# A graph-attention layer with residual and normalization: hints for the loops' jumps, and an opening in another order

## The chip, the cores and the metric

One core of one Trainium2 chip. Times are microseconds of device time of the whole program, the median of several runs; lower is better. Before the change: 731.92 us, the median of 3 runs (731.53 to 733.56).

## What is computed

x is 8192 x 64 (fp32), adj is 8192 x 8192 (int32, zeros and ones), W is 64 x 64, a is 128 x 1.

```python
h = x @ W
f1, f2 = h @ a[:64, 0], h @ a[64:, 0]
e = leaky_relu(f1[:, None] + f2[None, :], 0.01)
e = where(adj > 0, e, -1e12)
h_prime = softmax(e, axis=1) @ h
y = x + elu(h_prime)
out = (y - mean(y)) / sqrt(var(y) + 1e-5)      # per row
```

## The kernel before

The attention matrix is never formed with exponentials of its own. For an edge with f1 + f2 positive the weight is a product of a factor of the row and a factor of the column, and for a negative one it is another such product. So each column block of h is multiplied beforehand by two sets of column factors (q, kind 0 and kind 1), split into a high and a low half-precision part (`weigh`, lines 228 to 239, into `parts`), and TensorE multiplies them with two matrices of zeros and ones: the edges with a positive sum (`pos8`) and those with a negative one (`neg8`). The row factors (`ab`) come in at the end.

The rows are taken in S = 8 super-blocks of 1,024 rows, the columns in CH = 8 chunks of 1,024, each of D = 4 pairs of 128-column blocks; a super-block so has ND = 32 pairs (index d). The five engines run their own programs, tied by semaphores.

- SP (lines 312 to 347) loads W twice, a, x (2 MB) and the rows of x for the residual, in this order.
- GpSimd (349 to 416) makes the identity, issues the adjacency loads (`load`, 360 to 367; two halves of 512 KB in SBUF for each chunk, cast from int32 to bytes on the way; 8 chunks fit), takes the maximum of f2 over all partitions (379), weighs the chunks 1 to 7 of kind 1 during the first super-block (387 to 389), each ahead of one chunk's load for the next super-block, and finishes the rows of the super-block before (`aggregate` and what follows, 393 to 411). A load for the next super-block waits until the chunk was turned by TensorE and looked at by VectorE (362 to 364).
- ScalarE (418 to 520) takes over half of TensorE's opening products, forms q and `ab` by exponentials, then for each pair two `sign`s of 1,024 columns (448), up to four pairs ahead, and empties half of the accumulators at the seam between super-blocks (`take_low`).
- VectorE (522 to 773) takes the other half of the opening products, adds up h by quarters (`quarter`, 536 to 539, at four places in the opening), scales q (567), weighs chunk 0 of both kinds (570, 571) and the chunks 1 to 7 of kind 0 during the first super-block (653 to 655). For each pair it forms `pos` (581), looks at the marks (621) and forms `neg` (587); at the seam it empties the other half of the accumulators (`take_high`, 590 to 602), after the second pair of the new super-block.
- TensorE (775 to 867) transposes x (801), multiplies with W and a (808), spreads f1 over the partitions (780), then for each pair: product with `pos`, transposition of the pair after next (`turn`, 817 to 825, line 823), product with `neg` (line 838). At pairs 2 and 4 it also spreads the next super-block's f1.

TensorE's loop covers the super-blocks 0 to 6 and the last is written out behind it (865 to 867); VectorE's covers 1 to 6 (`over_supers`, 221 to 226), ScalarE's two at a time (500). At the head of a super-block TensorE waits until VectorE and ScalarE have emptied the accumulators (835, 836):

```python
if d == 0 and c == 0:
    hold(pe, free, s * AB + b + 1)
```

After TensorE's end VectorE alone finishes the last super-block and the checks of the inputs' range.

Of the kernel before, what the change touches and what calls it, by code (L numbers as in the profile page):

```python
# [7 lines left out]
P = 128  # L8
ALU = mybir.AluOpType
ACT = mybir.ActivationFunctionType  # L10
AX_X = mybir.AxisListType.X
# [21 lines left out]
def gat_layer(nc, x, adj, W, a, out):  # L33
# [21 lines left out]
    with ExitStack() as ctx:  # L55
# [27 lines left out]
        stat = sb("stat", [P, 1], F32)  # L83
        bound = sb("bound", [P, 5], F32)
# [33 lines left out]
        wide = sums  # L118
# [10 lines left out]
        stat_ready, fmax_ready, shift_ready = sem("stat_ready"), sem("fmax_ready"), sem("shift_ready")  # L129
# [91 lines left out]
        def over_supers(eng, one):  # L221

            one(0, True, False)
            with eng.Fori(1, S - 1) as s:
                one(s, False, False)
            one(S - 1, False, True)

        def weigh(e, link, kind, c):

            blocks = slice(B * c, B * c + B)  # L230
            w = q[:, kind, blocks].rearrange("p (t o) -> p t o", o=1).to_broadcast([P, B, F1])
            high, low = parts[:, blocks, kind, 0:F1], parts[:, blocks, kind, F1:GC]
            if e is nc.gpsimd:
                e.tensor_tensor(wide[:, kind], h[:, blocks], w, ALU.mult)  # L234
                link(e.tensor_tensor(high, h[:, blocks], w, ALU.mult))
            else:
                link(e.tensor_tensor(wide[:, kind], h[:, blocks], w, ALU.mult))  # L237
                link(e.tensor_copy(high, wide[:, kind]))
            return e.tensor_tensor(low, wide[:, kind], high, ALU.subtract)  # L239
# [73 lines left out]
        def _(sp):  # L313
# [5 lines left out]

            sp.dma_start(w_in[0:F, :], W).then_inc(w_loaded, 16)  # L320
# [3 lines left out]
            sp.dma_start(x_all.rearrange("p g e f -> p g (e f)"), x.rearrange("(g p e) f -> p g (e f)", p=P, e=HALF)) \  # L324
                .then_inc(x_loaded, 16)
# [24 lines left out]
        def _(pool):  # L350
# [27 lines left out]
            pool.wait_ge(stat_ready, 1)  # L378
            nc.gpsimd.partition_all_reduce(fmax[:, 0:1], stat[:], P, RMAX).then_inc(fmax_ready, 1)
# [39 lines left out]
        def _(act):  # L419
# [14 lines left out]
            act.wait_ge(z_ready, 1)  # L434
            nc.scalar.activation(ab[:, :, :, 0], z[:], ACT.Exp).then_inc(ab_ready, 1)
# [39 lines left out]
            def one(s, side, first, last):  # L475
                for c in range(CH):
                    if first:
# [4 lines left out]
                    for i in range(D):  # L482
                        d = c * D + i
                        if d == 0:
# [436 lines left out]
```

## Time and profile before

| | |
|---|---|
| median of 3 runs | 731.92 us (731.53 to 733.56) |
| the profiled execution | 730.87 us, its span 728.7 us |
| mean granted TensorE clock | 0.949 of full speed |
| TensorE products, busy | 630.5 us, 87% |
| VectorE | 605.4 us, 83% |
| ScalarE | 568.8 us, 78% |
| GpSimd | 236.5 us, 32% |
| moved by DMA | 75.20 MB into or out of SBUF; 272.66 MB read from HBM |

The span runs from the first to the last instruction of one profiled execution. A busy time is a mean over stages that have different limits. In the rows below a line shows start or duration in microseconds, the engine, the line of the kernel, the operation, what it writes and reads, and in square brackets the idle time of the engine ahead of it with what ended it; "issue" there means that the profile shows nothing that the engine waited for.

### The profile page before, as it was taken

What the parts mean: (1) busy time and instruction counts of PE and PEld (TensorE: products, weight loads), DVE (VectorE), ACT (ScalarE), POOL (GpSimd) and SP (SyncE); (2) the same over time, 40 slices, a digit from 0 to 9 for tenths busy, and PEclk for the clock granted to TensorE, in tenths of its full rate; (3) what the DMA queues carried; (4) which work ended last, traced back from release to release, by engine and by line L of the source; (5) the groups of instructions that cost most, each with busy time, mean ns of one, the idle gap of its engine ahead of it and who ended that gap; (6) DMA issues with size and microseconds to landing.
All of it is one profiled execution on the core that took longest, in us unless ns stands there. A gap on an engine that the chain in (4) does not pass through costs nothing.

```text
span 728.7 us, 26078 instructions
## 1 busy us (share of the span) xinstructions
PE 630.5 (87%) x10467; PEld 624.3 (86%) x10467; DVE 605.4 (83%) x1031; ACT 568.8 (78%) x596; POOL 236.5 (32%) x322
## 2 busy tenths in 40 slices
PE   4488888699978999699988999699996999899970
PEld 4488787699978999699988999699996999899970
DVE  2899996589985999689984999579994899888986
ACT  2497786779967999679967899679967999699920
POOL 5153542423334234423234234422244233321110
PEclk9889999899998999999998999899998999999995
DMA  8999999999999999999999999999999999993000
GB/s 169 105 107 106 107 108 107 108 108 108 107 128 108 107 108 123 112 108 108 107 128 107 108 108 111 123 107 108 108 127 108 107 107 108 127 106 35 2 31 16
DMA packets 74418, 75.20 MB, mean 103 GB/s; under 512 B 2624, under 2 KB 74304, under 8 KB 74304
## 3 DMA queue, kind: packets, MB, share of 16 engines
q0 software_dynamic: 67584, 67.12, 97.7%
q1 hardware_dynamic: 4816, 4.49, 2.0%
q8 instruction: 100, 1.64, 0.8%
q10 hardware_dynamic: 1904, 1.84, 0.8%
q14 instruction: 14, 0.11, 0.0%
HBM read 272.66 MB, written 2.10 MB: 377 GB/s over the span
## 4 chain that ended last, share of the span: by engine, by line
PE 74%; DVE 12%; issue 9%; ACT 2%; DMA 1%; POOL 1%; DVEq 0%; SPq 0%; ACTq 0%; POOLq 0%
PE acc L838 57%; PE turned L823 15%; DVE edges L587 2%; DVE edges L581 2%; ACT signs L448 2%; PE turned L780 2%; DVE seen L621 1%; DMA edges<-in_x_dram 1%; PE acc L801 1%; DVE f1row L532 1%; DVE sums L237 1%; DVE sums L532 1%; DVE sums L602 1%; PE acc L808 0%; DVE hcol L538 0%
## 5 line engine op out<-in xcount | busy, mean ns | idle before, releaser
L448 ACT ACTIVATE signs<-f1row,f2huge 128x1024 fp8e4<-128x1024 f32 x512 | 542.5, 1141 | 47.6 <-DVE edges L581 46.9
L838 PE MATMUL acc<-parts,edges 128*128 128x130 f16 x8192 | 524.1, 223 | 53.3 <-issue 37.4
L838 PEld LDWEIGHTS acc<-parts,edges 128*128 128x128 fp8e5 x8192 | 489.2, 99 | 55.7 <-issue 55.4
L581 DVE TENSOR_TENSOR edges<-turned,signs 128x512 int32<-128x512 int32 x256 | 175.0, 684 | 91.5 <-PE turned L823 86.7
L621 DVE TENSOR_TENSOR seen<-seen,marks 128x512 int32<-128x512 int32 x256 | 206.9, 808 | 0.0
L367 POOL DMA_DIRECT2D marks<-in_adj_dram x128 | 97.4, 764 | 318.3 <-DVE seen L621 246.3
L587 DVE TENSOR_TENSOR edges<-turned,edges 128x512 int32<-128x512 int32 x256 | 174.2, 681 | 0.0
L823 PE MATMUL turned<-ident,marks 128*128 128x128 bf16 x2048 | 160.1, 222 | 9.1 <-DVE f1row L532 5.2
L823 PEld LDWEIGHTS turned<-ident,marks 128*128 128x128 bf16 x2048 | 128.3, 100 | 12.1 <-issue 8.4
L421 ACT COPY raw<-acc 128x390 f32<-128x390 f32 (+1 forms) x24 | 9.2, 456 | 59.4 <-PE acc L838 59.4
L245 POOL TENSOR_TENSOR sums<-raw 128x520 f32<-128x520 f32 x7 | 7.8, 1113 | 31.5 <-DVE sums L602 31.5
L285 POOL TENSOR_TENSOR tiny<-tiny 128x8 f32<-128x8 f32 x21 | 6.5, 309 | 35.4 <-DVE tiny L280 34.3
L469 ACT ACTIVATE sums<-sums 128x512 f32<-128x512 f32 x8 | 5.0, 630 | 15.2 <-DVE sums L262 15.2
L532 DVE COPY f1row<-turned 128x512 f32 (+1 forms) x14 | 9.6, 689 | 7.3 <-PE turned L780 7.3
L780 PE MATMUL turned<-ident,f1col 128*128 128x128 f32 x112 | 15.6, 282 | 0.1
L234 POOL TENSOR_TENSOR sums<-h,q 128x520 f32<-128x520 f32 x7 | 8.9, 1268 | 19.7 <-issue 19.7
L247 POOL TENSOR_TENSOR sums<-sums,ab 128x520 f32<-128x520 f32 x14 | 14.5, 1056 | 0.5
L780 PEld LDWEIGHTS turned<-ident,f1col 128*128 128x128 f32 x112 | 13.6, 190 | 0.3 <-issue 0.3
L258 POOL TENSOR_TENSOR sums<-sums,tiny 128x512 f32<-128x512 f32 x7 | 10.2, 1457 | 8.2 <-DVE tiny L612 8.1
L405 POOL TENSOR_TENSOR xin<-xin,sums 128x512 f32<-128x512 f32 x7 | 8.4, 1196 | 11.0 <-DVE sums L263 10.9
L407 POOL TENSOR_TENSOR xin<-xin,sums 128x512 f32<-128x512 f32 x7 | 10.7, 1525 | 0.5
L239 POOL TENSOR_TENSOR parts<-sums,parts 128x520 f16<-128x520 f32 x7 | 9.7, 1379 | 0.5
(115 smaller groups left out, 214.2 us busy)
## 6 DMA issues: line engine op xcount, KB each, us to landing
marks<-in_adj_dram POOLq DMA_DIRECT2D x128, 512.0 KB, 37.1
edges<-in_x_dram SPq DMA_DIRECT2D x1, 2048.0 KB, 8.5
xin<-in_x_dram SPq DMA_DIRECT2D x8, 256.0 KB, 9.0
out_dram<-dev ACTq DMA_DIRECT2D x7, 256.0 KB, 9.2
out_dram<-dev SPq DMA_DIRECT2D x1, 256.0 KB, 2.1
w_in<-in_L_gnn_W_dram SPq DMA_DIRECT2D x2, 16.0 KB, 2.1
a_in<-in_L_gnn_a_dram SPq DMA_DIRECT2D x1, 0.5 KB, 2.4
```

Of the source, the lines that this page charges most:

```text
L247: last = e.tensor_tensor(sums[:, kind], sums[:, kind], ab[:, kind, bass.ds(s * T, T)].to_broadcast([P, T, F1]), ALU.mult)
L258: return e.tensor_tensor(num, num, recip.to_broadcast([P, T, F]), ALU.mult)
L367: nc.gpsimd.dma_start(marks4[:, c, rows], adj_halves[s, c, half]).then_inc(adj_loaded[c][half], 16)
L407: nc.gpsimd.tensor_tensor(xin[:], xin[:], below, ALU.add).then_inc(y_ready, 1)
L448: nc.scalar.activation(signs8[:, d % 4, :, c], f1row[:, side], ACT.Relu, bias=f2huge[:, 2 * d + c:2 * d + c + 1], scale=HUGE, saturate=Fal ...
L532: return nc.vector.tensor_copy(dst, src)
L581: nc.vector.tensor_tensor(pos32[:, d % 4], turned32[:, d % 2], signs32[:, d % 4], ALU.bitwise_and) \
L587: nc.vector.tensor_tensor(neg32[:, d % 4], turned32[:, d % 2], pos32[:, d % 4], ALU.bitwise_xor) \
L621: nc.vector.tensor_tensor(seen[:], seen[:], marks32[:, c, i], ALU.bitwise_or).then_inc(seen_made, 1)
L780: last = nc.tensor.matmul(bank[:, P * i:P * i + P], col[:, i:i + 1].to_broadcast([P, P]), ident[:], start=True, stop=True)
L823: last = nc.tensor.transpose(turned[:, d % 2, P * k:P * k + P], words[:, d // D % CH, k, pairs_of(d % D)], ident16[:])
L838: last = nc.tensor.matmul(at(kind, k), made[:, d % 4, P * k:P * k + P, c], parts[:, t, kind], start=(d == 0 and c == 0 and k == k0), stop= ...
```

## The change

- The three loops over super-blocks (TensorE, ScalarE, VectorE) are written with `hint_back_edge=True`: at the head of each pass the engine is told that the loop's closing branch will jump back.
- The maximum of f2 over the partitions goes from GpSimd to TensorE and VectorE: TensorE transposes the 128 partial maxima into one row, VectorE takes their maximum, TensorE spreads it over the partitions by a product with one column, between the two halves of f1's spread.
- VectorE weighs only blocks 0 and 1 of kind 0 before the first pair, and the other six of chunk 0 within the first pair, after `neg` and ahead of the look. Chunk 0 of kind 1 goes to GpSimd.
- The four sums of h leave the opening and follow the third pair of the chunks 0 to 3 in the first super-block.
- GpSimd weighs all eight chunks of kind 1 first, and only then issues the loads for the second super-block.
- SP loads x ahead of W and a. ScalarE forms `ab` after the second pair's signs, and each chunk's squares after its signs.

```diff
         def over_supers(eng, one):
             one(0, True, False)
-            with eng.Fori(1, S - 1) as s:
+            with nc.Fori(1, S - 1, engines=[eng.engine], hint_back_edge=True) as s:
...
-        def weigh(e, link, kind, c):
+        def weigh(e, link, kind, t0, t1):
-            blocks = slice(B * c, B * c + B)
+            blocks = slice(t0, t1)
+            wide = sums[:, kind, 0:t1 - t0]
...
+            sp.dma_start(x_all..., x...).then_inc(x_loaded, 16)
             sp.dma_start(w_in[0:F, :], W).then_inc(w_loaded, 16)
...
-            sp.dma_start(x_all..., x...).then_inc(x_loaded, 16)
...
-            pool.wait_ge(stat_ready, 1)
-            nc.gpsimd.partition_all_reduce(fmax[:, 0:1], stat[:], P, RMAX).then_inc(fmax_ready, 1)
             pool.wait_ge(q_scaled, 1)
+            for c in range(CH):
+                if c:
+                    pool.wait_ge(parts_ready[1], c)
+                weigh(nc.gpsimd, link, 1, B * c, B * c + B).then_inc(parts_ready[1], 1)
             for s in range(S):
                 for c in range(CH):
-                    if s == 0 and c + 1 < CH:
-                        pool.wait_ge(parts_ready[1], c + 1)
-                        weigh(nc.gpsimd, link, 1, c + 1).then_inc(parts_ready[1], 1)
...
-            act.wait_ge(z_ready, 1)
-            nc.scalar.activation(ab[:, :, :, 0], z[:], ACT.Exp).then_inc(ab_ready, 1)
...
+                        sign(s, side, d)
+                        if d == 0 and not last:
+                            next_f1(s)
+                        if d == 1 and first:
+                            act.wait_ge(z_ready, 1)
+                            nc.scalar.activation(ab[:, :, :, 0], z[:], ACT.Exp).then_inc(ab_ready, 1)
...
-            with act.Fori(0, S // 2 - 1) as u:
+            with nc.Fori(0, S // 2 - 1, engines=[act.engine], hint_back_edge=True) as u:
...
-                if product in (("h", 6), ("h", 10)):
-                    quarter(product[1] // 4 - 1)
...
                     dve.wait_ge(f12c_ready, 1)
+                    dve.wait_ge(stat_turned, 1)
+                    nc.vector.reduce_max(top[:], f1wide[0:1, 1, 0:P], AX_X).then_inc(top_ready, 1)
...
-            quarter(2)
-            dve.wait_ge(fmax_ready, 1)
+            dve.wait_ge(top_spread, 1)
+            copy(fmax[:, 0:1], f1wide[:, 1, P:P + 1]).then_inc(top_taken, 1)
...
-            quarter(3)
             dve.wait_ge(q_ready, 1)
             nc.vector.tensor_scalar(q[:], q[:], SCALE, None, ALU.mult).then_inc(q_scaled, 1)
...
-            for kind in range(2):
-                weigh(nc.vector, link, kind, 0).then_inc(parts_ready[kind], 1)
+            weigh(nc.vector, link, 0, 0, 2).then_inc(parts_ready[0], 1)
...
                         with_sign(s, d)
-                        look(s, c, i)
-                        without_sign(s, d)
+                        if d == 0 and first:
+                            without_sign(s, d)
+                            dve.wait_ge(parts_ready[0], 1)
+                            weigh(nc.vector, link, 0, 2, B).then_inc(parts_ready[0], 1)
+                            look(s, c, i)
+                        else:
+                            look(s, c, i)
+                            without_sign(s, d)
...
+                        if i == 2 and first and c < 4:
+                            quarter(c)
...
                     pe.wait_ge(f12c_ready, 1)
+                    if g == 0:
+                        pe.wait_ge(stat_ready, 1)
+                        nc.tensor.transpose(f1wide[0:1, 1, 0:P], stat[:], ident[:]).then_inc(stat_turned, 1)
+                    else:
+                        pe.wait_ge(top_ready, 1)
+                        nc.tensor.matmul(f1wide[:, 1, P:P + 1], top[:].to_broadcast([1, P]), ident[0:1, 0:1],
+                                         start=True, stop=True).then_inc(top_spread, 1)
...
             turn(0, 0)
+            pe.wait_ge(top_taken, 3)
             turn(0, 1)
...
                     if d % D == 0:
-                        for kind in range(2):
-                            pe.wait_ge(parts_ready[kind], d // D + 1)
+                        pe.wait_ge(parts_ready[0], d // D + min(d, 1) + 1)
+                        pe.wait_ge(parts_ready[1], d // D + 1)
+                    if d == 1:
+                        pe.wait_ge(parts_ready[0], 2)
...
-            with pe.Fori(0, S - 1) as s:
+            with nc.Fori(0, S - 1, engines=[pe.engine], hint_back_edge=True) as s:
```

## Rows read from the trace of the kernel before

**Rows 1.** TensorE's waits from 131 us on: in total, times, longest.

```profile
PE acc L838 <- issue: 35.7, 6, 6.3
...
PE acc L838 <- DVE sums L602: 2.0, 1, 2.0
```

**Rows 2.** Timeline at a jump back (third super-block) and at the last super-block: start, us.

```profile
216.34 0.34 DVE L602 TENSOR_TENSOR sums<-sums,acc 128x195 f32<-128x195 f32 x1
...
220.14 1.89 PE L838 MATMUL acc<-parts,edges 128*128 128x130 f16 x16 [5.46 <-issue]
...
632.14 1.55 PE L838 MATMUL acc<-parts,edges 128*128 128x130 f16 x16 [1.96 <-DVE sums L602]
```

**Rows 3.** DMA view, 100 to 200 us, TensorE's instruction queue: packets, MB, share.

```profile
q8 instruction: 14, 0.23, 0.8%
```

**Rows 4.** The page's slices (40 of 18.2 us): busy tenths of the DMA engines.

```profile
DMA  8999999999999999999999999999999999993000
```

**Rows 5.** The last two adjacency loads with their landing, and TensorE's end.

```profile
L367 POOL DMA_DIRECT2D marks<-in_adj_dram x2: 742/742/742, 626.8 to 627.7; - x2
...
DMA to landing us min/median/max: 35.3/37.5/39.7
...
693.78 0.61 PE L823 MATMUL turned<-ident,marks 128*128 128x128 bf16 x8
...
701.01 4.70 PE L838 MATMUL acc<-parts,edges 128*128 128x130 f16 x80
```

**Rows 6.** Timeline of the opening, from the products of h on.

```profile
16.81 7.41 PE L808 MATMUL acc<-wblk,parts 128*128 128x132 f32 x64
...
20.57 2.02 DVE L538 TENSOR_REDUCE hcol<-h 128x65 f32<-128x1040 f32 x1
...
26.17 0.23 DVE L549 TENSOR_SCALAR f12c<-f 128x128 f32<-128x128 f32 x1
...
26.54 2.02 PE L780 MATMUL acc<-ident,f12c 128*128 128x128 f32 x16 [2.32 <-DVE f12c L549]
...
30.84 0.38 POOL L379 PARTITION_ALL_REDUCE fmax<-stat  x1 [9.59 <-issue]
...
33.04 8.42 ACT L448 ACTIVATE signs<-f1row,f2huge 128x1024 fp8e4<-128x1024 f32 x8
...
38.90 1.89 PE L838 MATMUL acc<-parts,edges 128*128 128x130 f16 x16 [8.26 <-DVE edges L581]
...
39.62 0.68 DVE L581 TENSOR_TENSOR edges<-turned,signs 128x512 int32<-128x512 int32 x1
...
42.24 1.24 POOL L234 TENSOR_TENSOR sums<-h,q 128x520 f32<-128x520 f32 x1 [11.02 <-issue]
```

**Rows 7.** Windows, busy us (x instructions) of one engine: ScalarE, VectorE, GpSimd, VectorE.

```profile
28.55:32.13 3.58, 1.19 (x4) 1.00 1.12 102
...
34.19:36.01 1.82, 1.75 (x4) 0.50 1.12 105
...
42.24:46.50 4.26, 4.18 (x3) 0.94 1.12 107
...
37.82:128.30 90.48, 82.78 (x122) 0.95 1.12 107
```

**Rows 8.** Start: SP's issue of x, its landing (page), and GpSimd's AFFINE_SELECT.

```profile
2.69 0.60 SPq L324 DMA_DIRECT2D edges<-in_x_dram  x1
...
edges<-in_x_dram SPq DMA_DIRECT2D x1, 2048.0 KB, 8.5
...
8.32 0.28 POOL L353 TENSOR_SCALAR_AFFINE_SELECT ident<-ident 128x128 f32<-128x128 f32 x1 [7.38 <-issue]
```

**Rows 9.** Timeline, end of the first super-block: TensorE and VectorE.

```profile
121.02 1.73 PE L838 MATMUL acc<-parts,edges 128*128 128x130 f16 x16 [3.56 <-POOL parts L239]
...
123.65 0.69 DVE L581 TENSOR_TENSOR edges<-turned,signs 128x512 int32<-128x512 int32 x1 [4.53 <-PE turned L823]
```

**Rows 10.** Landing of the loads issued at 47.9 and 48.8 us.

```profile
DMA to landing us min/median/max: 50.0/52.2/54.4
```

More of the change, by code:

```diff
@@ L83, in gat_layer @@
         stat = sb("stat", [P, 1], F32)
+        top = sb("top", [1, 1], F32)
         bound = sb("bound", [P, 5], F32)
@@ L117, in gat_layer @@
         z = sb("z", [P, 2, NB], F32)
-        wide = sums
         alone, recip, mean, var, rstd, work = (tiny[:, i] for i in range(6))
@@ L223, in over_supers @@
             one(0, True, False)
[L224 removed]
+            with nc.Fori(1, S - 1, engines=[eng.engine], hint_back_edge=True) as s:
                 one(s, False, False)
             one(S - 1, False, True)
[L228 to L231 removed]
+        def weigh(e, link, kind, t0, t1):
+            blocks = slice(t0, t1)
+            wide = sums[:, kind, 0:t1 - t0]
+            w = q[:, kind, blocks].rearrange("p (t o) -> p t o", o=1).to_broadcast([P, t1 - t0, F1])
             high, low = parts[:, blocks, kind, 0:F1], parts[:, blocks, kind, F1:GC]
             if e is nc.gpsimd:
[L234 removed]
+                e.tensor_tensor(wide, h[:, blocks], w, ALU.mult)
                 link(e.tensor_tensor(high, h[:, blocks], w, ALU.mult))
             else:
[L237 to L239 removed]
+                link(e.tensor_tensor(wide, h[:, blocks], w, ALU.mult))
+                link(e.tensor_copy(high, wide))
+            return e.tensor_tensor(low, wide, high, ALU.subtract)
         def aggregate(e, link, s):
@@ L476, in one @@
                 for c in range(CH):
+                    for i in range(D):
+                        d = c * D + i
+                        if d == 0 and not first:
+                            hold(act, f1row_taken, s * 2)
+                        if d == 2 and not first:
+                            take_low(s - 1)
+                        sign(s, side, d)
[4 more added lines that the diff above has]
+                            nc.scalar.activation(ab[:, :, :, 0], z[:], ACT.Exp).then_inc(ab_ready, 1)
                     if first:
@@ L481, in one @@
                                              accum_out=squares[:, c:c + 1]).then_inc(squares_ready, 1)
-                    for i in range(D):
-                        d = c * D + i
-                        if d == 0:
-                            if not first:
-                                hold(act, f1row_taken, s * 2)
-                            if not last:
-                                next_f1(s)
-                        if d == 2 and not first:
-                            take_low(s - 1)
-                        sign(s, side, d)
                     if c == CH - 1 and first:
@@ L557, in _ @@
                     nc.vector.tensor_scalar(bound[:, 1:2], bound[:, 1:2], -1.0, None, ALU.mult).then_inc(bound_ready, 1)
-            quarter(2)
-            dve.wait_ge(fmax_ready, 1)
-            nc.vector.tensor_scalar(fmax[:, 1:2], fmax[:, 0:1], -1.0, None, ALU.mult)
-            nc.vector.tensor_scalar(fmax[:, 2:3], fmax[:, 0:1], -SLOPE, None, ALU.mult).then_inc(shift_ready, 1)
+            dve.wait_ge(top_spread, 1)
+            copy(fmax[:, 0:1], f1wide[:, 1, P:P + 1]).then_inc(top_taken, 1)
+            nc.vector.tensor_scalar(fmax[:, 1:2], f1wide[:, 1, P:P + 1], -1.0, None, ALU.mult).then_inc(top_taken, 1)
+            nc.vector.tensor_scalar(fmax[:, 2:3], f1wide[:, 1, P:P + 1], -SLOPE, None, ALU.mult).then_inc(top_taken, 1)
+            dve.wait_ge(top_taken, 3).then_inc(shift_ready, 1)
             link(nc.vector.tensor_scalar(z[:, 0], f12[:, :, 0], fmax[:, 0:1], 1.0 - SLOPE, ALU.add, ALU.mult))
```

11 lines of the change are left out of this document (6 added, 5 removed).

## The prediction, made before the result was known

> **What bounds the kernel now.** I read four views, in this order. The page's engine table puts TensorE first; so whatever keeps TensorE idle counts, and its waits are the next view. There are eight super-blocks (passes over 1,024 rows, 32 pairs of column blocks each). After the first of them TensorE's waits come to 35.7 us in six waits for "issue", that is, for nothing that the profile shows, and 2.0 in one wait for VectorE [rows 1]. The timeline says where they lie: each stands at the start of a super-block. Six super-blocks are entered by the loop's jump back and pay some 6 us each (5.46 in the row shown); the last one is written out behind the loop, is reached by running on, and pays 1.96 for the same waits [rows 2]. In the jump shown VectorE had emptied the first accumulator at 216.68 (216.34 + 0.34), yet TensorE started at 220.14. So the jumps themselves cost 35.7 - 6 x 1.96 = 23.9 us, 4.0 each. What is missing is probably code: TensorE's instructions come in packets of 16 KB, 14 in 100 us, one per 7.1 us [rows 3].
>
> The DMA view gives the second limit. The adjacency loads keep the DMA engines full from the second slice to the 36th, 656 us [rows 4]. The last load, issued at 627.7, landed after 39.7 us, at 667.4; TensorE turns its first block at 693.78 and ends at 705.71 [rows 5]. So TensorE can come at most 26.4 us earlier before it waits for this load.
>
> **The change, part by part.**
>
> *Jump hints.* By the row of the last super-block [rows 2], a jump whose code is there would cost 1.96, like running on: 23.9 won over six jumps. The bounds are 0 (the hint does nothing) and 23.9; I take 23.9, as both rows have the same waits and differ in the jump alone. The loop's end is the other side: the hint says that the jump is taken, after the seventh pass it is not, and the code behind the loop may be missing there. That costs nothing, or what a jump costs now, 4.0. TensorE first uses up the packet it is in, of which 0 to 7.1 us of work are left [rows 3]; a stall of 4.0 minus that rest averages 4.0 x 4.0 / (2 x 7.1) = 1.1. I take 1.1: net 22.8. For the loops of VectorE and ScalarE I count nothing: none of TensorE's waits at a jump names either of them [rows 1], and both reach their jumps ahead of TensorE.
>
> *Opening.* Two sums of h, 2.02 us each, leave VectorE's copies [rows 6]. TensorE's last product of h ends at 24.22 (16.81 + 7.41) and is then copied in about 0.6, so f12c can start at 24.8, not 26.17: 1.4 won. From f12c to the start of the weights at 34.19 [rows 7] it took 8.0 us, of which GpSimd's maximum is the larger part: it began at 30.84, after 9.59 us of "issue", though its input follows f12c at once. Now: f12c and stat 0.35; one transpose, 0.3 (an estimate; sixteen of L780 take 2.02 in a row); the spread of f1, 2.02, with the small product in its middle, 0.1; ScalarE's copy and two exponentials 1.2 [rows 7]; the scaling 0.25 (f12c's 0.23, the same size). The maximum of 128 numbers (0.2, by f12c's row of 128) and three fmax operations on VectorE run beside the spread. 24.8 + 4.3 = 29.1. The half of PSUM that stat and top use is not needed before the second turn.
>
> GpSimd then weighs its first eight blocks, three instructions in 4.2 us [rows 7], so TensorE starts at 33.4 instead of 38.90 [rows 6]: 5.5 won. An unseen cost lurks here: after the maximum GpSimd sat 11.02 us before its first TENSOR_TENSOR [rows 6], and 7.38 before AFFINE_SELECT [rows 8]; both look like the loading of a function. If TENSOR_TENSOR must be loaded once the loads are issued, at 21.25 (30.84 - 9.59), it is ready at 32.3 by the longer row: 3.2 late. If AFFINE_SELECT's load brought it, 0. I take 0, since a CAST and two MEMSETs followed AFFINE_SELECT at once, and keep 3.2 for the range.
>
> The Trainium skill, GPSIMD Engine Reference, Instruction dispatch, puts the first call of a freshly loaded function at about 6 us. By that figure my estimate is 21.25 + 6 = 27.3, ahead of q, and the sum stays; the rows show 7.4 to 11.0, which is longer.
>
> *First super-block.* VectorE is busy for 82.78 of 90.48 us there [rows 7]: it sets the pace, and to it the sums go. ScalarE's first two signs (1.05 each [rows 6]) now end at 31.2. VectorE's three operations on a pair take 1.8 (37.82 to 39.62 [rows 6, 7]); with the other six blocks of weights, 1.5 (three quarters of 1.75 and links), and 0.5 for GpSimd beside them, the second pair begins at 35.1 instead of 39.62: 4.5 won. The four sums cost 4 x 2.02 = 8.1. The wait for GpSimd's last weights goes: TensorE idled 3.56 for them, and VectorE behind it 4.53 [rows 9]. Of VectorE's other 3.2 us of idle time in that window (90.48 - 82.78 - 4.53) I count half as gone, as it no longer catches up with TensorE: 1.6. 4.5 - 8.1 + 4.5 + 1.6 = 2.5 won. The bounds: 8 (5.5 and 2.5) if the sums fit into idle time, and -3 if GpSimd's function is late and its eight weighings in a row hold up VectorE more than now. I take 2.5, from the rows of VectorE, the engine that was full.
>
> *GpSimd's queue.* The eight weighings (34 us) stand ahead of the loads for the next super-block, so the first of these goes out near 63, not 47.9. The load issued at 47.9 landed 50 us later [rows 10]: it only queued, so nothing is lost. A function load (11 us by the longest row) moves from the last weights to the first aggregate of sums; that is needed by VectorE's reciprocal eight pairs later, which covers it.
>
> *SP's queue.* x (2 MB) goes out near 0.7, not 2.69, and lands 8.5 us later [rows 8], with the weights right behind. The first adjacency load cannot go out before GpSimd's AFFINE_SELECT at 8.32, whose 7.38 us of waiting now run beside x for longer, and TensorE needs the identity made there; so TensorE's start stays, and the loads land earlier by 0 to 1.9 us: I take 0.5. On ScalarE the squares and the third exponential move behind signs; VectorE, the slower one, covers them.
>
> **Sum.** TensorE's chain: 22.8 + 2.5 = 25.3. The last load allows 26.4 + 0.5 = 26.9, so the chain still sets the end, barely. The profiled execution took 730.87 (span 728.7); less 25.3 that is 705.6. The median of the runs is 1.05 above that execution: 706.6.
>
> **The rivals.**
>
> *The loads set the end* (0.15). If the exit costs nothing or the opening wins more, the gain stops at 26.9: 705.0. For it speaks how thin the margin is; TensorE would then wait for the last block near 667 us.
>
> *The hint does nothing* (0.12). The block at the loop's head is asked for after the jump as now, and six gaps of 6 us stay: 731.9 - 2.5 = 729.4. For it: the gap comes at every jump, so nothing learns. Against: TensorE's code comes by DMA [rows 3], and nothing in the rows forbids an earlier request. The Trainium skill, Runtime: NRT & Kernel Launch, Instruction fetch mechanics, has this rule: prefetch is purely sequential, and a taken branch beyond the held pages stalls for a fetch. The six gaps agree; no row has a hinted jump.
>
> *Half* (0.11). Only the first packet is there, and the next comes late: 12 of the 23.9 are won: 731.9 - 12 - 2.5 = 717.4.
>
> *Slower* (0.04). The hint, given at the head of a pass, fetches the far packet at once in place of the one that TensorE needs next, and is lost 80 us later at the jump. Then each of the seven passes pays a fetch of 4.0 in its first pairs: 28 lost, 2.5 won, 757. With nothing won at the jumps it decides from 0.4 us a pass on.
>
> **How the numbers follow.** The forecast itself has 0.58, from 705 (the loads stop it) to 712.1 (an opening of -3 adds 5.5, an exit of 4.0 adds 2.9; hardly both). With the loads that is 0.73; reaching up to the half case takes in 0.8: 703 (loads earlier by 1.9, runs 0.6 lower) to 719.5 (half, opening 0). What can be told from no change is 0.3%, 2.2 us. The forecast, the loads and the half case are faster (0.84), as is half of the idle hint (0.06); the rest of that is the same (0.05) or slower (0.01), and the slower rival makes it 0.05.
>
> **What would show it.** Right: TensorE's waits at the starts of super-blocks fall from 35.7 to about 12 us and are ended by VectorE's emptying of the accumulators (L602 now); TensorE starts the main product near 33.4; its wait of 3.56 for GpSimd is gone; VectorE is nearly full to 126. Wrong: gaps of 6 us ended by "issue" remain (the hint is idle); a new wait in the first pairs of a pass (slower); TensorE waits for adjacency loads in the last super-block (the loads bind); GpSimd's first weights start after 32 (the function is late).

## The result and the profile after

The kernel after takes 727.01 us (median of 4 runs, 726.22 to 727.8) against 732.65 us (median of 4, 731.53 to 733.56) for the kernel before in the same comparison: a ratio of 0.9941, 95% interval 0.9919 to 0.9963. It is 5.6 us faster; forecast were 25.3, with a range of 703 to 719.5. The profiled span went from 728.7 to 725.2 us.

TensorE's waits from 125 us on, kernel after (in total, times, longest); the line of the main product is now L855:

```profile
PE acc L855 <- issue: 27.6, 7, 4.6
...
PE acc L855 <- DVE sums L603: 2.0, 1, 2.0
PE acc L855 <- ACT raw L423: 0.8, 1, 0.8
```

The row to compare is the first of [rows 1]. The waits at the jumps are still there and still name nothing; they are shorter (the longest 4.6, not 6.3). One of the seven is a small one of 0.84 in the last super-block, so the six jumps hold 26.8 us, 4.5 each, where they held 35.7, 6.0 each. That is 8.9 us won where 23.9 were forecast. Two waits are new, both in the last super-block: this small one and one for ScalarE.

Timeline of the kernel after, the opening (start, us, engine, line, ...):

```profile
0.74 0.46 SPq L322 DMA_DIRECT2D edges<-in_x_dram  x1
...
11.83 0.28 POOL L355 TENSOR_SCALAR_AFFINE_SELECT ident<-ident 128x128 f32<-128x128 f32 x1 [10.89 <-issue]
...
27.53 0.23 DVE L549 TENSOR_SCALAR f12c<-f 128x128 f32<-128x128 f32 x1 [0.52 <-ACT f L423]
...
31.86 0.23 DVE L569 TENSOR_SCALAR q<-q 128x128 f32<-128x128 f32 x1 [0.89 <-ACT q L435]
...
32.17 1.16 POOL L236 TENSOR_TENSOR sums<-h,q 128x520 f32<-128x520 f32 x1 [7.45 <-DVE q L569]
...
35.74 1.39 DVE L239 TENSOR_TENSOR sums<-h,q 128x390 f32<-128x390 f32 x1
...
36.31 1.89 PE L855 MATMUL acc<-parts,edges 128*128 128x130 f16 x16 [3.64 <-DVE edges L588]
37.16 1.10 DVE L240 CAST parts<-sums 128x390 f16<-128x390 f32 x1
...
38.30 1.39 DVE L241 TENSOR_TENSOR parts<-sums,parts 128x390 f16<-128x390 f32 x1
...
41.07 0.68 DVE L582 TENSOR_TENSOR edges<-turned,signs 128x512 int32<-128x512 int32 x1
...
63.49 1.54 POOL L369 DMA_DIRECT2D marks<-in_adj_dram  x2
```

Read it against [rows 6, 8]. AFFINE_SELECT, on which the identity and so TensorE's first product hang, starts at 11.83 instead of 8.32. The whole opening is late by that: f12c starts at 27.53, after its old time of 26.17, not before it. From f12c on the path is short, as meant: 8.8 us to the main product (36.31 - 27.53) where it was 12.7. GpSimd's first weights start 0.31 us after q (31.86), with no wait of their own. VectorE's other six blocks of weights, beside GpSimd's unbroken row of weighings, take 1.39 + 1.10 + 1.39 = 3.9 us.

The seams and the end, timeline of the kernel after:

```profile
217.66 1.89 PE L855 MATMUL acc<-parts,edges 128*128 128x130 f16 x16 [4.47 <-issue]
...
625.04 1.94 PE L855 MATMUL acc<-parts,edges 128*128 128x130 f16 x16 [1.97 <-DVE sums L603]
...
628.04 1.15 ACT L423 COPY raw<-acc 128x390 f32<-128x390 f32 x3 [11.30 <-issue]
...
628.67 3.69 PE L855 MATMUL acc<-parts,edges 128*128 128x130 f16 x32 [0.84 <-ACT raw L423]
629.06 11.56 ACT L448 ACTIVATE signs<-f1row,f2huge 128x1024 fp8e4<-128x1024 f32 x11
...
631.36 0.69 DVE L582 TENSOR_TENSOR edges<-turned,signs 128x512 int32<-128x512 int32 x1 [5.80 <-issue]
...
635.06 0.67 PE L855 MATMUL acc<-parts,edges 128*128 128x130 f16 x9 [0.84 <-issue]
...
697.06 4.70 PE L855 MATMUL acc<-parts,edges 128*128 128x130 f16 x80
```

At the last seam TensorE itself loses nothing (1.97 by the old 1.96 of [rows 2]), but 10 us later, at 635.06, it has a wait of 0.84 with nothing named, which the kernel before does not have. ScalarE stands for 11.30 us with nothing named before its copies. VectorE's 5.80 follow from that, by the order of the program: its next operation needs the third pair's two signs, which ScalarE makes only behind its copies. The second of them ends near 631.16 (629.06 and two of the eleven), and VectorE goes on at 631.36. At the last super-block's start (625.04 by 632.14) TensorE is 7.1 us ahead of before; at its end (697.06 + 4.70 by [rows 5]) it is 3.95 ahead. The last super-block gave back 3.15.

Inside the super-blocks something was given back too: the six seams are 8.9 us shorter and the first super-block ends 0.8 earlier (its last product starts at 130.80, not 131.63), 9.7 together, of which only 7.1 are left at 625. The windows show where. First the kernel before, at a jump, over a whole super-block and at the start of the last one (busy us of TensorE, its weight loads, VectorE, ScalarE and GpSimd with their instructions, then TensorE's granted clock, DMA share, GB/s):

```profile
301.00:303.00 2.00, 0.11 (x2) 0.14 (x3) 0.00 (x0) 2.00 (x3) 1.92 (x3) 0.78 1.13 110
303.00:305.00 2.00, 2.00 (x20) 2.00 (x19) 0.00 (x0) 2.00 (x3) 1.83 (x3) 0.50 1.13 107
305.00:307.00 2.00, 2.00 (x33) 2.00 (x32) 1.14 (x2) 1.88 (x3) 1.92 (x2) 0.86 1.12 111
...
302.90:385.60 82.70, 76.08 (x1296) 75.46 (x1296) 69.22 (x115) 69.68 (x70) 27.82 (x41) 0.97 1.12 112
...
632.00:646.00 14.00, 13.72 (x211) 13.59 (x212) 10.67 (x18) 14.00 (x15) 7.75 (x7) 0.88 1.12 107
```

The same of the kernel after:

```profile
297.00:299.00 2.00, 0.00 (x0) 0.00 (x0) 0.92 (x4) 2.00 (x3) 1.00 (x1) 0.74 1.11 105
299.00:301.00 2.00, 1.31 (x13) 1.27 (x14) 0.00 (x0) 2.00 (x3) 1.92 (x3) 0.50 1.13 109
301.00:303.00 2.00, 2.00 (x22) 2.00 (x20) 0.35 (x1) 2.00 (x3) 1.78 (x3) 0.50 1.12 111
303.00:305.00 2.00, 2.00 (x23) 2.00 (x22) 2.00 (x3) 2.00 (x3) 1.89 (x2) 0.55 1.12 106
...
300.00:382.00 82.00, 77.06 (x1298) 76.58 (x1296) 69.48 (x115) 69.28 (x70) 27.87 (x40) 0.96 1.12 112
...
625.00:639.00 14.00, 12.14 (x157) 11.48 (x158) 7.51 (x13) 10.96 (x13) 7.81 (x7) 0.76 1.12 108
```

While TensorE stands at the jump its granted clock falls to 0.50, the lower level of 1.2 GHz, and TensorE works at that level for a while once it is back: some 2.5 us in the jump of before (303 to 305 and part of the next window), some 5 in that of after. So an earlier restart falls in part on half speed. The jump shown of before is the mildest of its six: in the first 8 us behind the six restarts the granted clock is 0.63 to 0.83 in the kernel before, 0.74 on the mean, and 0.65 to 0.69 in the kernel after, 0.68 on the mean. From the first jump to the last super-block the same products keep TensorE busy for 462.9 us instead of 460.3, which gives back 2.6 us of the 8.9. In the first 14 us of the last super-block the mean clock is 0.76 instead of 0.88. So the profile's account at TensorE's end is 8.9 (seams) + 0.8 (first super-block) - 2.6 (inside the super-blocks) - 3.15 (the last one) = 3.95. That is about the distance of the two profiled executions, 730.87 and 727.04 us; the medians lie 5.6 apart, as the profiled execution of the kernel before was one of its faster ones.

### The profile page after: what moved, and what is told of

The parts are those of the page before. It is cut to its first block, busy times and chain, and to the rows that moved or that the text cites. A ratio compares the mean times of both kernels' runs of the same rounds, so it can differ in the third digit from the quotient of the medians.

```text
span 725.2 us, 26101 instructions
## 1 busy us (share of the span) xinstructions
PE 636.8 (88%) x10470; PEld 629.4 (87%) x10470; DVE 604.7 (83%) x1033; ACT 568.0 (78%) x596; POOL 239.9 (33%) x324
## 4 chain that ended last, share of the span: by engine, by line
PE 82%; DVE 9%; issue 7%; ACT 1%; DVEq 0%; POOL 0%; ACTq 0%; POOLq 0%
PE acc L855 62%; PE turned L839 16%; PE turned L789 2%; DVE edges L588 1%; PE acc L817 1%; DVE edges L582 1%; DVE hcol L540 1%; DVE seen L622 1%; PE acc L810 1%; DVE f1row L534 1%; ACT signs L448 1%; DVE parts L240 1%; DVE sums L239 1%; DVE sums L534 1%; DVE sums L603 0%
## 5 line engine op out<-in xcount | busy, mean ns | idle before, releaser
L855 PE MATMUL acc<-parts,edges 128*128 128x130 f16 x8192 | 529.4, 224 | 39.0 <-issue 28.4
L855 PEld LDWEIGHTS acc<-parts,edges 128*128 128x128 fp8e5 x8192 | 493.5, 100 | 42.5 <-issue 41.5
L622 DVE TENSOR_TENSOR seen<-seen,marks 128x512 int32<-128x512 int32 x256 | 201.0, 785 | 0.9 <-issue 0.9
L236 POOL TENSOR_TENSOR sums<-h,q 128x520 f32<-128x520 f32 x8 | 10.5, 1308 | 8.0 <-DVE q L569 7.4
L260 POOL TENSOR_TENSOR sums<-sums,tiny 128x512 f32<-128x512 f32 x7 | 10.2, 1458 | 7.6 <-DVE tiny L613 7.5
L407 POOL TENSOR_TENSOR xin<-xin,sums 128x512 f32<-128x512 f32 x7 | 8.4, 1195 | 11.0 <-DVE sums L265 10.9
```

What stands on the lines that cost most here:

```text
L236: e.tensor_tensor(wide, h[:, blocks], w, ALU.mult)
L260: return e.tensor_tensor(num, num, recip.to_broadcast([P, T, F]), ALU.mult)
L622: nc.vector.tensor_tensor(seen[:], seen[:], marks32[:, c, i], ALU.bitwise_or).then_inc(seen_made, 1)
L855: last = nc.tensor.matmul(at(kind, k), made[:, d % 4, P * k:P * k + P, c], parts[:, t, kind], start=(d == 0 and c == 0 and k == k0), stop= ...
```

## The experiments

Unless another kernel is named, each is the kernel after with the edit shown. Kernels of one comparison ran beside the same runs of the kernel before.

**First comparison: the parts** (before 730.57). Without any hint:

```diff
-            with nc.Fori(0, S - 1, engines=[pe.engine], hint_back_edge=True) as s:
+            with pe.Fori(0, S - 1) as s:
...
-            with nc.Fori(1, S - 1, engines=[eng.engine], hint_back_edge=True) as s:
+            with eng.Fori(1, S - 1) as s:
...
-            with nc.Fori(0, S // 2 - 1, engines=[act.engine], hint_back_edge=True) as u:
+            with act.Fori(0, S // 2 - 1) as u:
```

> The changed kernel with its three loops as before, without hints. Theory (each hinted jump of TensorE saves some 1.5 us, the hints of ScalarE and VectorE cost 3.2 us once, at the exit after the seventh super-block): TensorE's six idle times ahead of the second to seventh super-block are 5.5 to 6.3 us again instead of 4.4 to 4.6, and the waits of 11.3 us (ScalarE) and 5.8 us (VectorE) for issue at the last super-block are gone; the sum is +9 - 3.2, so about 5 us slower than the changed kernel's 727.0: 730 to 733. Rival (the hints change nothing; the shorter gaps and the exit's stalls come from where the code now lies): gaps of 4.5 us and the stalls at the exit stay, time 727.

731.4 us, ratio 1.0016 (1.0000 to 1.0032). TensorE's waits, kernel without hints:

```profile
PE acc L855 <- issue: 36.6, 6, 6.2
```

The jumps are back at 6.1 each, the stalls of ScalarE and VectorE at the exit are gone, and nothing is won: the rest of the change by itself, with x in front, is worth nothing, and all that the change wins comes from the hints, 4.4 us by the medians (5.5 by the ratios, as the two kernels ran in different comparisons).

The hint on TensorE alone (only the last two edits of that diff):

> The changed kernel with the hint on TensorE's loop alone. Theory: gaps of 4.4 to 4.6 us stay, the stalls of ScalarE and VectorE at the exit go, and the last super-block takes 73.6 us from its first product to TensorE's end as in the kernel before, not 76.7: 3.1 us faster than the changed kernel, 723.9. Rival (the stalls at the exit come from where the code lies): they stay and the time stays at 727.

725.05 us, ratio 0.9924 (0.9896 to 0.9951), and TensorE's wait for ScalarE's copies is gone. Against 731.4 TensorE's hint is worth 6.3, and those of ScalarE and VectorE seem to cost 2.0 (1.2 by the ratios); the intervals of this kernel and the kernel after overlap, so the fourth comparison repeats it. TensorE has a wait of 1.22 for "issue" at 633.63 here, 8 us into the last super-block; the kernel without hints has none there.

The load of x put back behind those of W and a, hints as in the kernel after:

```diff
-            sp.dma_start(x_all.rearrange("p g e f -> p g (e f)"), x.rearrange("(g p e) f -> p g (e f)", p=P, e=HALF)) \
-                .then_inc(x_loaded, 16)
             sp.dma_start(w_in[0:F, :], W).then_inc(w_loaded, 16)
...
+            sp.dma_start(x_all.rearrange("p g e f -> p g (e f)"), x.rearrange("(g p e) f -> p g (e f)", p=P, e=HALF)) \
+                .then_inc(x_loaded, 16)
             rows_in(0)
```

> The changed kernel with x loaded behind W and a, as in the kernel before. Theory (x, sent 2 us earlier, holds up what GpSimd loads ahead of AFFINE_SELECT): AFFINE_SELECT starts at 8.3 instead of 11.8 us, the main product at about 33.5 instead of 36.3, the last adjacency load lands near 667 instead of 670; 2.8 us faster than the changed kernel if the first super-block keeps the lead, 724.2, and 0 to 1 us if VectorE, full in the first super-block, eats it. Rival (AFFINE_SELECT's start scatters from run to run): it stays near 11.8 and the time at 727.

723.77 us, ratio 0.9911 (0.9886 to 0.9936): 3.2 faster than the kernel after by the medians, 2.2 by the ratios; the intervals overlap. In the profiles TensorE is 3.65 us ahead at its first main product (32.66 by 36.31) and 3.9 at its last (697.8 by 701.8). Timeline of this kernel, the opening:

```profile
2.69 0.60 SPq L326 DMA_DIRECT2D edges<-in_x_dram  x1
...
7.90 0.28 POOL L355 TENSOR_SCALAR_AFFINE_SELECT ident<-ident 128x128 f32<-128x128 f32 x1 [6.97 <-issue]
...
23.99 0.23 DVE L549 TENSOR_SCALAR f12c<-f 128x128 f32<-128x128 f32 x1 [0.52 <-ACT f L423]
...
32.66 1.89 PE L855 MATMUL acc<-parts,edges 128*128 128x130 f16 x16 [3.53 <-DVE edges L588]
```

With x issued at 2.69, AFFINE_SELECT has 6.97 us of "issue" ahead of it; with x at 0.74 it has 10.89. Over all seventeen kernels, the two first ones among them, this wait is 6.97 to 7.73 in the nine with x behind and 10.18 to 11.52 in the eight with x ahead. That the order sets it is shown; what the wait is for is not, as the DMA view of the first 13 us has no instruction packet in either kernel. With x behind, the opening comes out as forecast: f12c at 24.0 (24.8), the main product at 32.66 (33.4); over the six kernels with x behind and the sums moved they lie at 23.99 to 25.46 and 32.66 to 34.13.

TensorE's passes written out, so that it has no jump; no hints, x ahead:

```diff
-            with nc.Fori(0, S - 1, engines=[pe.engine], hint_back_edge=True) as s:
-                super_block(s, False)
-            super_block(S - 1, True)
+            for s in range(S):
+                super_block(s, s == S - 1)
```

> The changed kernel with TensorE's seven passes written out one after the other, no loop and no hint on any engine. Theory (the jump's whole cost is code that is not there): all seven idle times at the seams are about 2.0 us, ended by VectorE's emptying of the accumulators; against the changed kernel 6 x 2.5 = 15 us and the exit's 3.1 less, 709, unless another engine then sets the seams' pace. Rival (the seams cost 4 us because of the waits that meet there, not of the jump): gaps of 4 us and more stay, 724 to 727.

706.11 us, ratio 0.9667 (0.9640 to 0.9694). TensorE's waits, written-out passes:

```profile
PE acc L855 <- DVE sums L603: 14.9, 7, 2.2
PE turned L839 <- DMA marks<-in_adj_dram: 5.5, 5, 1.7
```

Every seam now costs 2.1 us (14.9 / 7) and names VectorE's emptying of the accumulators; and the adjacency loads, the second limit of [rows 4, 5], show as 5.5 us of waits.

**Second comparison: where the hint stands, and the jump alone** (before 730.99). TensorE's hint alone, but given ahead of pair 28 or 31 of the pass (counted from 0) instead of at its head, so that less can push the fetched code out before the jump:

```diff
                 for d in range(ND):
+                    if d == at:
+                        mark()
...
-            with nc.Fori(0, S - 1, engines=[pe.engine], hint_back_edge=True) as s:
-                super_block(s, False)
...
+                super_block(s, False, 28, lambda: marked.append(pe.mark_branch_hint_location()))
+                nc.regs_alu(count, count, 1, op=mybir.AluOpType.add)
+                pe.br_lt(count, S - 1, on_true="late_loop", on_false="late_end").branch_hint(marked[0])
```

> The changed kernel with a hint on TensorE's loop alone, given ahead of the 29th of a pass's 32 pairs, some 9 us before the jump, instead of at the pass's head. Theory A (a hint fetches the far code at once, and over the 80 us of a pass it is pushed out again): the six idle times at the jumps fall from 4.6 us to some 2, the loop's exit pays instead; 10 us or more faster than the kernel with the hint at the head (725.1): 715 or less. Theory B (the hint only tells which way the branch will go, the fetch still starts at the branch): 4.6 us stay, 725.

> As the run with the hint ahead of the 29th pair, but ahead of the last pair, some 2 us before the jump. Theory A: the fetch starts 2 us before the jump and so saves up to 2 us more of each 4.6 us: gaps of 2.5 to 3, time 713 to 718. Theory B: 4.6 us stay, 725.

724.24 and 724.65 us, ratios 0.9902 (0.9869 to 0.9935) and 0.9915 (0.9882 to 0.9948); the longest waits at the jumps are 4.6 and 4.5. The place makes no difference to the jump: the numbers are those of Theory B. The hint isn't lost on the way, it brings only part of what is missing. The late wait in the last super-block is 1.25 us with the hint at pair 28; with the hint at pair 31 none shows there.

The kernel before, unchanged but for TensorE's passes written out in the same way:

> The kernel before with nothing changed but TensorE's passes written out one after the other. Theory (a jump's cost is 4.0 us over running on, as the rows of before have it): 23.9 us less than its 730.6: 706.7, all seven idle times at the seams 2.0 us, and TensorE waits little or not at all for loads. Rival (part of the 4 us comes back in the pairs that follow a seam, where VectorE and ScalarE are then late): 710 to 715.

705.08 us, ratio 0.9644 (0.9612 to 0.9676), 25.9 faster. TensorE's waits:

```profile
PE acc L838 <- DVE sums L602: 14.9, 7, 2.1
```

So the 23.9 of [rows 1, 2] were there to be had.

Passes written out, no hints, x behind W:

> The changed kernel with TensorE's passes written out, no hints, and x loaded behind W and a. Theory (the adjacency loads set the end once the jumps are gone; x in front delays them by 4 us): the last load lands at 666 to 667 instead of 670.7, TensorE waits for loads in the last super-block by some us or not at all, and the time is 4 us below that of the written-out kernel with x in front (706.1): 702. Rival (TensorE's chain sets the end there): it gains only what the opening gains, as far as VectorE lets it through: 703 to 706, with no wait for loads.

703.37 us (702.75 to 703.53), ratio 0.9621 (0.9589 to 0.9652). TensorE's waits:

```profile
PE acc L855 <- DVE sums L603: 14.9, 7, 2.2
...
PE turned L839 <- DMA marks<-in_adj_dram: 1.3, 1, 1.3
```

This is faster than the kernel before and the kernel after. With the first load issued 3.2 us earlier (9.34 by 12.50) and the last one landing 3.2 earlier (665.9 by 669.1), TensorE waits for them 1.3 us instead of 5.5. Against the kernel before with its passes written out, the rest of the change wins 1.7 us, and the intervals overlap.

**Third comparison: what the jump waits for, and two parts of the opening** (before 730.24). From the second super-block on only a quarter of each load's bytes, once without hints and once with TensorE's, one run each, so that the times have no interval. Three of four rows of each load are left out, and their edges stay those of the first super-block:

```diff
-                    rows = slice(HALF * half, HALF * half + HALF)
-                    nc.gpsimd.dma_start(marks4[:, c, rows], adj_halves[s, c, half]).then_inc(adj_loaded[c][half], 16)
+                    some = 1 if s else HALF
+                    rows = slice(HALF * half, HALF * half + some)
+                    nc.gpsimd.dma_start(marks4[:, c, rows], adj_halves[s, c, half][:, 0:some]) \
+                        .then_inc(adj_loaded[c][half], 16)
```

> The changed kernel without hints, with a quarter of the adjacency loads' bytes from the second super-block on (one of four rows of each load; the edges of the other rows stay those of the first super-block, so most of the output is another). The DMA engines are then idle most of the time while a jump is taken. Theory (a jump waits for TensorE's code to be fetched through the DMA engines, behind the adjacency loads): TensorE's gaps at the jumps, 6.3 us with the full loads, fall by a third or more, to about 4. Rival (a jump has a fixed cost in the engine): 6.3 us stay.

> As the run without hints and with a quarter of the loads' bytes, with the hint on TensorE's loop. Theory (a hinted jump still waits for one fetch, an unhinted one for two in a row): the gaps fall from 4.6 us to some 3 or less and stay below those of the run without hints. Rival A (the hinted jump's rest is a fixed cost of the engine): 4.6 us stay. Rival B (the hint saves only time in the queue behind the loads): both runs have the same gap.

721.05 and 713.06 us. TensorE's waits, light loads without hints:

```profile
PE acc L857 <- issue: 25.6, 6, 4.7
```

TensorE's waits, light loads with its hint:

```profile
PE acc L857 <- DVE sums L605: 11.9, 5, 3.1
PE acc L857 <- issue: 8.4, 2, 4.4
```

A seam that is run on to costs 2.1, so a jump costs on top: full loads without hint 36.6 / 6 - 2.1 = 4.0, with it 26.8 / 6 - 2.1 = 2.4; light loads without hint 25.6 / 6 - 2.1 = 2.2, with it 0.4 on the mean at four of six jumps ((11.9 - 2.0) / 4 - 2.1) and 2.1 at the other two. So what the jump waits for is held up by the loads, and is not a fixed cost of the engine alone. The hint takes 1.6 off under full loads and 1.8 at those four jumps under light ones. At the other two, the last ones, it takes off next to nothing; why is open. What a jump waits for can be counted in the DMA view (queue: packets, MB, share). In a gap of the kernel without hints, 380.1 to 386.4 us:

```profile
q8 instruction: 2, 0.03, 2.5%
```

and in one of the kernel after, 377.1 to 381.7 us:

```profile
q8 instruction: 1, 0.02, 1.3%
```

Two packets of TensorE's instructions are fetched while it stands without a hint, one with it, and so it is at all six jumps of both kernels. The hint saves one of two fetches. Over the whole execution the page counts 86 packets with the passes written out, 96 in the kernel after, 100 in the kernel before and 101 in the kernel after without hints; over all six jumps and the exit the hints so save four or five.

The four sums of h back in the opening (x behind W, all hints):

```diff
+                if product in (("h", 6), ("h", 10)):
+                    quarter(product[1] // 4 - 1)
...
+            quarter(2)
...
+            quarter(3)
...
-                        if i == 2 and first and c < 4:
-                            quarter(c)
```

> The changed kernel with x behind W (723.8), and the four sums of h at their old places in the opening. Theory (VectorE sets the first super-block's pace, so that the sums, 8.1 us, cost about as much there as they saved at the start): the main product starts 1.5 to 2 us later than 32.7, VectorE has 8 us less to do in the first super-block, and the first super-block ends earlier by 0 to 6: 718 to 724. Rival (the first super-block has room for the sums): 2 us slower, 726.

723.45 us, ratio 0.9916 (0.9888 to 0.9944), against 723.77 with the sums moved: no difference. The main product starts at 38.02 instead of 32.66, yet the first super-block's last product starts at 127.4 instead of 127.9. VectorE is full there, as forecast (busy for 90.4 of the 95.2 us from 32.7 to 127.9 with the sums moved), so what leaves its opening comes back before the super-block ends.

GpSimd's weighings back between its loads (x behind W, all hints):

```diff
-            for c in range(CH):
-                if c:
-                    pool.wait_ge(parts_ready[1], c)
-                weigh(nc.gpsimd, link, 1, B * c, B * c + B).then_inc(parts_ready[1], 1)
+            weigh(nc.gpsimd, link, 1, 0, B).then_inc(parts_ready[1], 1)
...
+                    if s == 0 and c + 1 < CH:
+                        pool.wait_ge(parts_ready[1], c + 1)
+                        weigh(nc.gpsimd, link, 1, B * c + B, B * c + 2 * B).then_inc(parts_ready[1], 1)
```

> The changed kernel with x behind W (723.8), but GpSimd weighs only chunk 0 first and each other chunk ahead of one load for the second super-block, as the kernel before. Theory (the weights of the last chunk again come behind GpSimd's function change after the sum of h, and TensorE waits 3.6 us for them): slower by 2 to 4 us, 726 to 728. Rival (the weighings in a row hold up VectorE's two-input operations, 1.4 us instead of 0.7 at the start, and cost what they gain): within 1 us of 723.8, or faster.

727.92 us, ratio 0.9971 (0.9950 to 0.9992), 4.2 slower than with the weighings ahead. TensorE's waits from 100 to 135 us in this kernel:

```profile
PE acc L855 <- POOL parts L241: 4.2, 1, 4.2
```

The wait of [rows 9] is back. This is the part of the new opening that earns something.

**Fourth comparison: the hints of ScalarE and VectorE** (before 730.93). TensorE's hint alone, x behind W:

> The kernel after with x's load behind those of W and a, and the hint on TensorE's loop alone. Theory (the hints of ScalarE and VectorE cost 2 to 3 us at the exit, x ahead of W costs 3.2, and the two add up): 720.5 to 722, and TensorE's wait of 0.8 for ScalarE's copy at the exit is gone. Rival (the hints of ScalarE and VectorE cost nothing, the 2.0 between the kernel after and the one with TensorE's hint alone was scatter between comparisons): 723 to 724.5.

721.45 us, ratio 0.9877 (0.9850 to 0.9903), 2.3 faster than the same with all hints. With the first comparison that makes two pairs, 2.0 and 2.3 apart by the medians (1.2 and 2.5 by the ratios); in both the intervals overlap, so that the loss is likely, not certain. TensorE's late wait is 1.52 us here.

Written-out passes and x behind W, with the hint on ScalarE's loop alone, and on VectorE's alone:

> TensorE's passes written out, x behind W, VectorE's loop plain, ScalarE's loop with its hint. Theory (a hinted loop of ScalarE misses its code at the exit, 11 us; TensorE, which here reaches the last super-block without a stop of its own, cannot hide it): ScalarE shows one wait of about 11 for issue where its loop ends, and since its copies empty half of the accumulators there, TensorE waits 2 to 6 us more at the last seam: 705 to 709 against 703.4 without the hint. Rival (the stall is hidden by the signs made ahead): 703 to 704.

> TensorE's passes written out, x behind W, ScalarE's loop plain, VectorE's loop with its hint. Theory (VectorE's exit stalls 5.8 us by its own hint): VectorE shows one wait of about 5.8 for issue where its loop ends, TensorE waits 3 to 6 us for edges or for the emptying of its accumulators: 706 to 709. Rival (VectorE's 5.8 in the kernel after only echoed ScalarE's 11.3): no such wait, 703 to 704.

703.95 and 703.03 us, ratios 0.9638 (0.9614 to 0.9661) and 0.9625 (0.9601 to 0.9648): neither differs from 703.37. Waits from 590 to 660 us with ScalarE's hint (of ScalarE, VectorE and TensorE):

```profile
ACT raw L423 <- issue: 15.0, 1, 15.0
...
DVE edges L582 <- issue: 6.7, 4, 5.8
...
PE acc L855 <- ACT raw L423: 0.7, 1, 0.7
```

and with VectorE's (of ScalarE and VectorE):

```profile
ACT raw L423 <- PE acc L855: 6.5, 1, 6.5
...
DVE seen L622 <- issue: 2.9, 1, 2.9
```

The long stall belongs to ScalarE's hint; without it ScalarE stands there for 6.5 us anyway, waiting for TensorE's products, so the hint adds 8.5 of the 15.0. VectorE's 5.8 comes with it although its own loop is plain, as VectorE waits for the signs behind it, and is not there with VectorE's hint. VectorE's own hint shows as the 2.9, some 30 us behind the seam. My theory that these stalls cost 2 to 6 us fell for a TensorE that has no jump: from 590 to 660 us it waits 0.7 for ScalarE's copies and 0.9 for VectorE's edges in the first kernel, 1.7 for the edges in the second, and the times do not show it. In the kernels where TensorE jumps as well, the last super-block, from its first main product to its last, takes 76.5 and 76.7 us with all hints by 74.7 and 75.0 with TensorE's alone, and 73.35 in the kernel before. So 1.3 to 1.7 come with TensorE's own hint, about the size of its late wait of 1.2 to 1.5, and another 1.7 to 1.8 with the other two; that is where their 2 us lie. The granted clock in the first 14 us is 0.76 with all hints, 0.88 with TensorE's alone and in the kernel before, and 1.00 in the kernel without hints, whose last super-block takes 71.7. Whether the stalls lower the clock there was not tried.

## Why the prediction missed, step by step

**What bounds the kernel** held. The jumps cost 23.9 (25.9 with them taken out of the kernel before), and the loads are the second limit, reached once the jumps are gone.

**The step that failed first and most** is "a jump whose code is there would cost 1.96, like running on", with the 23.9 taken for the hint: the hint brings one of two packets. The seams fell by 8.9, and the lower clock behind each gap, for which the sum had no term, gave back 2.6. The rival "Half" had the mechanism, "only the first packet is there, and the next comes late", with too large a size: 12. Its time of 717.4 misses as well: besides the size and the clock, the opening gave 0.8 in place of 2.5, and the last super-block lost 3.15. The Trainium skill, Runtime: NRT & Kernel Launch, Instruction fetch mechanics, holds that a taken branch breaks the prefetch, and that this is one reason why kernels are best unrolled; the written-out kernels agree, 25.9 us faster than the kernel before and 25.3 faster than the kernel without hints.

**The exit** held for TensorE and failed for the others. Its 1.1 for code that is missing once the packet in hand is used up came out as a wait of 0.84, some 10 us behind the seam (1.2 to 1.5 with TensorE's hint alone). But "for the loops of VectorE and ScalarE I count nothing" failed at the exit, where ScalarE stalls for 11.3 us, VectorE waits 5.8 for its signs and some 2 us are probably lost, though at the jumps back it held. I had looked only at what these hints could win. The last super-block lost 3.15 in all, where 1.1 were counted.

**SP's queue**: "so TensorE's start stays" failed. The step itself said that AFFINE_SELECT's waiting would "run beside x for longer", and then gave that no price; it cost 3.5 us of start (11.83 by 8.32), loads issued 3.5 later (12.65 by 9.15 us, the last one landing at 670.2 by 667.4), and 2.2 to 3.2 us of the total. In the profiled executions the four misses account for the whole: 25.3 - 15.0 (seams) - 2.6 (clock) - 2.05 (last super-block) - 1.7 (first super-block) = 3.95, where the medians show 5.6.

**The opening** from f12c on was right to within 0.8 us once x is out of the way. GpSimd's function was not late (0 of the 0 to 3.2 kept); that its first weights start at 32.17, past the 32 named as a sign of that, comes from q, which was late with the whole opening. The sums cost what they saved: "TensorE's chain 2.5 won" came out as 3.7 with x behind (last product of the first super-block at 127.9 by 131.63), 0.8 with x ahead. Two of its terms were off and against each other: VectorE's six blocks beside GpSimd took 3.9, not 2.0; but VectorE's look at the marks (`seen`) fell from 948 to 747 ns on the mean over the first super-block (31 to 134 us), 6.8 us over 34 of them, which the sum did not have; with the weighings back between the loads it is 845. The likely reason, not tested apart, is that GpSimd is done with its weighings by 63.5.

**GpSimd's queue** held: the first load for the next super-block went out at 63.49 (forecast near 63), and no wait for it shows.

## What to carry to other kernels

Take a jump's cost out by writing the passes out where the program allows it, and read a hint as one packet saved, not as a jump for nothing. Price what a moved transfer does to waits that show no cause: a wait for "issue" near the start may itself be a transfer in the same queues. And when a gap is shortened, ask at what clock the engine comes back: part of the gain can be paid there.

## What the runs showed of the hardware

Under full loads a hinted jump costs TensorE 2.4 us more than running on, an unhinted one 4.0; with a quarter of the loads' bytes, 0.4 (at four jumps of six) and 2.2. The hint's place in the pass does not matter to the jump. The hint also costs TensorE a wait of 0.3 to 1.5 us where the loop is left, some 8 to 10 us into the code behind it, when it is given at the head of the pass or at pair 28.

GpSimd's first AFFINE_SELECT waits 7.0 to 7.7 us where SP issues a 2 MB transfer at 2.69 us, and 10.2 to 11.5 where it issues that transfer first, at 0.74. The Trainium skill, GPSIMD Engine Reference, Instruction dispatch, gives the first call of a freshly loaded function about 6 us; if the wait here is such a load, which no run shows, it is longer.

A hint on ScalarE's loop, two super-blocks long, makes it stand for 11 to 15 us where the loop ends, where it stands for 6.5 without the hint, and wins nothing at its jumps, where the kernel before shows no wait for "issue". VectorE's hint, on a loop of one super-block, shows 2.9.

In the jump shown of the kernel after TensorE's granted clock was at its lower level from about 298 to 305 us, after TensorE had stopped at 295. With the written-out passes and x behind, where it stands for 2.1 us at a seam, it was low for less, and behind one of the seams (the stretch from 447 to 524 us) not at all. Windows of that kernel:

```profile
289.00:291.00 2.00, 1.83 (x18) 1.72 (x19) 0.55 (x3) 2.00 (x3) 1.28 (x2) 0.59 1.12 105
291.00:293.00 2.00, 2.00 (x23) 2.00 (x22) 0.86 (x2) 2.00 (x3) 1.92 (x3) 0.56 1.13 110
293.00:295.00 2.00, 2.00 (x40) 2.00 (x37) 1.19 (x3) 2.00 (x3) 1.83 (x2) 1.00 1.12 111
...
447.00:524.00 77.00, 74.67 (x1295) 74.09 (x1293) 69.00 (x115) 68.53 (x70) 28.25 (x39) 1.00 1.12 112
```
